# Layer 1 scores and maxima as 32-row tiles, with three buffers of queries and keys

**Profile.** One profiled execution on the slowest core, in us unless ns is written; L12 is line 12 of the kernel. 1 busy time (PEld: TensorE's weight loads), 2 busy tenths in 40 slices (PEclk: granted clock), 3 DMA queues, 4 the chain that ended last, 5 costly groups with the idle time before them and its releaser, 6 DMA issues.

```text
span 634.7 us, 8399 instructions; the slowest of 8 cores (626.1 to 634.7 us)
## 1 busy us (share of the span) xinstructions
PE 570.7 (90%) x2924; PEld 363.1 (57%) x2924; DVE 402.9 (63%) x736; ACT 367.5 (58%) x551; POOL 264.5 (42%) x217
## 2 busy tenths in 40 slices
PE   6798979999998989998889889879999997989996
PEld 5444445654554445644455344445676776878885
DVE  4747845788677837767666666866463457655554
ACT  5457836676666655663554465555656645555653
POOL 2144644456435523556410211322433445556664
PEclk7989989999999989989999799989999998999999
DMA  4224732333221111100000000000000000000000
GB/s 121 62 68 116 193 76 80 99 84 84 83 51 33 34 39 35 33 0 1 1 2 1 1 0 1 2 1 2 1 1 1 0 2 2 0 18 1 2 0 18
DMA packets 16147, 21.35 MB, mean 34 GB/s; under 512 B 2369, under 2 KB 9826, under 8 KB 16098
## 3 DMA queue, kind: packets, MB, share of 16 engines
q1 hardware_dynamic: 16098, 20.74, 12.8%
HBM read 11.79 MB, written 0.55 MB: 19 GB/s over the span
## 4 chain that ended last, share of the span: by engine, by line
PE 60%; DVE 20%; ACT 10%; issue 6%; DMA 3%; POOL 1%; SPq 0%; POOLq 0%; ACTq 0%; DVEq 0%
PE ring L1345 36%; PE O L1345 12%; PE Y L1345 9%; DVE nm L1217 3%; DVE qk L1078 2%; DVE nm L1090 2%; DVE qk L1083 2%; ACT qk L855 2%; ACT qk L860 2%; DMA qk<-qk 2%; PE Y L1443 1%; DVE st L1042 1%; DMA Pt<-wmod 1%; ACT th L965 1%; DVE th L1293 1%
## 5 line engine op out<-in xcount | busy, mean ns | idle before, releaser
L1345 PE MATMUL ring<-qk 128*128 128x512 f32 (+1 forms) x640 | 192.5, 425 | 26.0 <-ACT qk L924 8.3
L1345 PEld LDWEIGHTS ring<-qk 128*128 128x128 f32 (+1 forms) x640 | 111.2, 193 | 107.6 <-issue 65.6
L794 POOL TENSOR_TENSOR hs<-hs,th 128x512 f32<-128x512 f32 x64 | 92.5, 1445 | 106.9 <-DVE th L1293 106.8
L1345 PE MATMUL O<-Pt,V 128*64 128x512 f32 (+1 forms) x512 | 106.2, 627 | 4.9 <-ACT hs L881 2.8
L1217 DVE TENSOR_REDUCE nm<-ring 128x2 f32<-128x1024 f32 x64 | 76.9, 1221 | 37.7 <-PE ring L1345 37.4
L1090 DVE TENSOR_REDUCE nm<-ring 128x2 f32<-128x1024 f32 x64 | 75.0, 1218 | 38.9 <-PE ring L1345 38.9
L871 ACT ACTIVATE Pt<-ring 128x1024 f32<-128x1024 f32 x64 | 65.4, 1022 | 55.6 <-PE ring L1345 54.9
L1293 DVE SCALAR_TENSOR_TENSOR th<-th,ring 128x512 f32<-128x512 f32 x64 | 44.0, 688 | 80.7 <-ACT th L965 80.7
L934 ACT ACTIVATE Pt<-ring 128x1024 f32<-128x1024 f32 x64 | 65.1, 1023 | 39.6 <-PE ring L1345 39.5
L753 POOL TENSOR_TENSOR PS<-PS,Pt 128x1024 f32<-128x1024 f32 x32 | 76.3, 2384 | 27.4 <-ACT Pt L871 26.6
L962 ACT ACTIVATE hs<-ring 128x512 f32<-128x512 f32 x64 | 38.3, 598 | 72.4 <-PE ring L1345 72.4
(11 more groups left out here) (188 smaller groups left out, 711.3 us busy)
## 6 DMA issues: line engine op xcount, KB each, us to landing
qk<-qk SPq DMA_DIRECT2D x64, 128.0 KB, 2.3
wgu<-wgu SPq DMA_DIRECT2D x8, 512.0 KB, 4.1
wd<-wd SPq DMA_DIRECT2D x8, 256.0 KB, 4.2
biasd<-tabx SPq DMA_DIRECT2D x1, 2048.0 KB, 13.9
xin<-x SPq DMA_DIRECT2D x4, 256.0 KB, 4.5
Pt<-wqkv SPq DMA_DIRECT2D x1, 768.0 KB, 7.7
Pt<-wmod SPq DMA_DIRECT2D x2, 256.0 KB, 5.6
out<-acc SPq DMA_DIRECT2D x4, 128.0 KB, 1.8
```

The source lines that it names most:

```text
L794: pool.tensor_tensor(hs[:, turn(ph, n), :], hs[:, turn(ph, n), :], th[:, n % 2, :], ALU.mult).then_inc(hs_up.sem, 1)
L1345: return pe.matmul(o, lhsT, rhs, start=start, stop=stop, **k)
```

**Starting point.**

- median of 3 runs: 639.24 us (635.93 to 642.26)
- the profiled execution: 636.5 us; span of its slowest core 634.7 us
- cores: 626.1 to 634.7 us, granted clock 0.958 to 0.982
- busy, share of the span: TensorE 90%, VectorE 63%, ScalarE 58%, GpSimd 42%
- chain that ended last: TensorE 60%, VectorE 20%, ScalarE 10%, issue 6%
- masks on GpSimd: 32 of 688 ns (median), from 286.2 to 448.1 us

**Computes.**

```python
q = (x @ Wq.T).reshape(B, S, H, d).transpose(0, 2, 1, 3)     # S 512, H 16, d 8
k = (x @ Wk.T).reshape(B, S, H, d).transpose(0, 2, 1, 3)
v = (x @ Wv.T).reshape(B, S, H, d).transpose(0, 2, 1, 3)
attn = softmax(einsum('bhsd,bhtd->bhst', q, k) * E ** -0.5, axis=-1) + rel_bias
out = layernorm(einsum('bhst,bhtd->bhsd', attn, v)) * ln_gamma + ln_beta
x = x + ga * out
h = layernorm(x) * (1 + cb) + sb
x = x + gb * mixture_of_experts(h)                           # 8 experts, dense
```

**Change tried.** The weights of queries and keys get a fourth, empty copy and are laid out by head: a head owns 32 rows, of which 24 hold the three copies and row 24 a one (keys) or the negative maximum (queries). A score or maximum is a matmul over the 32 rows of its head, and the two heads of a unit lie on neighbouring strips of 32 rows. There are no masks. ScalarE writes the rounded rows with a sign for each row, VectorE adds the rests to all 128 rows, and adds the transposed maxima to the queries (before, ScalarE copied them). A unit of maxima now holds two heads of one chunk of queries. Queries and keys have three buffers; the maxima of a group are half in the group two before it and half in the group one before, its projection is early in the group two before, and its transposed maxima come in the middle of the group before. The expert weights' split halves move into the space of layer 0's weights.

```diff
+    late = (1, G)
+    def maxima1(n, s):
+        if s >= 4:
+            return [(n + 2, s - 4)] if n + 2 < len(groups) and n + 2 not in late else []
+        if n + 1 == len(groups):
+            return []
+        return [(n + 1, 2 * s), (n + 1, 2 * s + 1)] if n + 1 in late else [(n + 1, s + 4)]
...
-                if nxt:
-                    add(nxt[0], "max1", nxt[1], 2 * jc + hp)
                 if jc and not hp:
                     add(k, "pv1", g, jc - 1)
+                if nxt and (jc, hp) == (2, 0):
+                    add(nxt[0], "mt1", nxt[1])
+                for m, i in maxima1(n, 2 * jc + hp):
+                    add(groups[m][0], "max1", groups[m][1], i)
+                if n + 2 < len(groups) and (jc, hp) == ((3, 1) if n + 2 == G else (0, 1)):
+                    add(groups[n + 2][0], "proj1", groups[n + 2][1])
...
-        if n + 2 < len(groups):
-            add(groups[n + 2][0], "proj1", groups[n + 2][1])
-        if nxt:
-            add(nxt[0], "mt1", nxt[1])
...
-        w1 = sb("w1", [P, 2, 2, G, 3, QR], F32R)
+        w1 = sb("w1", [P, 2, 2, H1, 4, DH1], F32R)
...
-        nm1 = sb("nm1", [P, 2, NC, HG])
+        nm1 = sb("nm1", [P, NC, P])
...
-        X1 = [qk[:, i, 0, 0, :] for i in range(2)]
-        K1 = [qk[:, i, 2:4, :, :].rearrange("p a b n -> p (a b) n") for i in range(2)]
+        X1 = [qk[:, 0, 0, 0, :], qk[:, 1, 0, 0, :], qk[:, 0, 1, 0, :]]
+        K1 = [qk[:, 0, 2, 0, :], qk[:, 1, 2, 0, :], qk[:, 0, 1, 1, :]]
...
+        def trio(ph, g):
+            return (g if ph.first else G + g) % 3
...
-            def proj1(ph, g):
-                t = ph.k
-                pool.wait_ge(lo1_up.sem, lo1_up.at(ph.path, t, 2 * g + 1))
-                for h in range(HG):
-                    pool.tensor_scalar(K1[g % 2][0:96, h, :], as32(ks[:, :]), mask[:, h:h + 1], 1.0,
-                                       ALU.mult, ALU.mult).then_inc(km_up.sem, 1)
...
-                act.activation(X1[g % 2][0:96, :], u[0:96, 0, :], COPY).then_inc(hi1_up.sem, 1)
-                act.wait_ge(km_up.sem, km_up.at(ph.path, t, HG * g - 1))
-                act.activation(ks[:, :], u[0:96, 1, :], COPY).then_inc(hi1_up.sem, 1)
-            def mt1(ph, g):
-                act.wait_ge(mt1_ps.sem, mt1_ps.at(ph.path, ph.k, g))
-                act.activation(X1[g % 2][96:100, :], unit(ph, "mt1", g)[0:4, 0, :], COPY).then_inc(m1_up.sem, 1)
+                act.activation(X1[trio(ph, g)], u[:, 0, :], ID, scale=signq[:, 0:1]).then_inc(hi1_up.sem, 1)
+                act.activation(K1[trio(ph, g)], u[:, 1, :], ID, bias=onerow[:, 0:1], scale=signk[:, 0:1]
+                               ).then_inc(hi1_up.sem, 1)
...
-                dve.tensor_tensor(X1[g % 2][32:64, :], u[32:64, 0, :], as32(X1[g % 2][32:64, :]), ALU.subtract
-                                  ).then_inc(lo1_up.sem, 1)
+                dve.scalar_tensor_tensor(X1[trio(ph, g)], u[:, 0, :], slot[:, 1:2], as32(X1[trio(ph, g)]), ALU.mult, ALU.add
+                                         ).then_inc(lo1_up.sem, 1)
...
-                dve.tensor_reduce(nm1[:, g % 2, 2 * half:2 * half + 2, h], unit(ph, "max1", g, k)[:, :, :], X,
+                row = 2 * QR * hp + 3 * DH1
+                dve.tensor_reduce(nm1[:, c, row:row + QR + 1:QR], unit(ph, "max1", g, k)[:, :, :], X,
                                   ALU.max, negate=True).then_inc(max1_up.sem, 1)
+            def mt1(ph, g):
+                dve.wait_ge(mt1_ps.sem, mt1_ps.at(ph.path, ph.k, g))
+                dve.tensor_tensor(X1[trio(ph, g)], unit(ph, "mt1", g)[:, 0, :], as32(X1[trio(ph, g)]), ALU.add
+                                  ).then_inc(m1_up.sem, 1)
...
+            def rows1(h):
+                return slice(QR * h, QR * h + QR)
...
-                    i = split3(u[0:96, k, :], w_hi, w_lo, hT[:, 0, :], hT[:, 1, :])
+                    w_hi, w_lo = w1_rows(0, k, g), w1_rows(1, k, g)
+                    i = split3(u[:, k, :], w_hi, w_lo, hT[:, 0, :], hT[:, 1, :])
...
-                for j in range(2):
-                    c = 2 * half + j
-                    i = mm(u[:, j, :], X1[b][0:96, c * P:(c + 1) * P], K1[b][0:96, h, :])
+                for i2 in range(2):
+                    r = rows1(2 * hp + i2)
+                    i = mm(u[:, i2, :], X1[b][r, c * P:(c + 1) * P], K1[b][r, :])
...
-                    i = pe.transpose(u[0:4, 0, c * P:(c + 1) * P], nm1[:, g % 2, c, :], ident[:, :])
+                    i = pe.transpose(u[:, 0, c * P:(c + 1) * P], nm1[:, c, :], ident[:, :])
...
-                    i = mm(u[:, i2, :], K1[b][:, 2 * hp + i2, jc * P:(jc + 1) * P], X1[b][:, :])
+                    r = rows1(2 * hp + i2)
+                    i = mm(u[:, i2, :], K1[b][r, jc * P:(jc + 1) * P], X1[b][r, :])
```

More of the change, by code:

```diff
@@ L11 @@
 X = mybir.AxisListType.X
+XY = mybir.AxisListType.XY
 CORES = 8
@@ L317, in build_program @@
         rev = sb("rev", [P, E0])
-        mask = sb("mask", [96, HG])
+        slot = sb("slot", [P, 4])
+        onerow = sb("onerow", [P, 1])
+        signq = sb("signq", [P, 1])
+        signk = sb("signk", [P, 1])
         neghalf = sb("neghalf", [P, NC])
@@ L354, in build_program @@
         oh = sb("oh", [P, NC, E0])
-        ks = sb("ks", [96, S], F32R)
         rz1 = sb("rz1", [P, NC, HG])
@@ L362, in build_program @@
         acc = sb("acc", [P, NC, D])
-        ws = sb("ws", [P, 2, 2, 2, FF // 2], F32R)
         V1 = V[:, :, :].rearrange("p c (h m) -> p c h m", h=H1)
-        X1 = [qk[:, i, 0, 0, :] for i in range(2)]
-        K1 = [qk[:, i, 2:4, :, :].rearrange("p a b n -> p (a b) n") for i in range(2)]
+        X1 = [qk[:, 0, 0, 0, :], qk[:, 1, 0, 0, :], qk[:, 0, 1, 0, :]]
+        K1 = [qk[:, 0, 2, 0, :], qk[:, 1, 2, 0, :], qk[:, 0, 1, 1, :]]
         OT = [oT[:, 0:2, :].rearrange("p a n -> p (a n)")[:, 0:S + 2 * P],
@@ L385, in build_program @@
         fTs = [fT, hT]
+        ws = (w0[:, :, :].rearrange("p a n -> p (a n)")[:, 0:4 * FF]
+              .rearrange("p (q a k n) -> p q a k n", q=2, a=2, k=2))
         stage = Pt[:, :, :, :].rearrange("p a b n -> p (a b n)")
@@ L425, in build_program @@
         s_init = sem("vector_init")
+        s_slots = sem("slot_columns")
         gates_ps = signal("gates_ps", 1, 1)
@@ L465, in build_program @@
         hi1_up = signal("hi1_up", 2 * G, 0)
-        m1_up = signal("m1_up", G, 0)
         p1_up = signal("p1_up", 2 * NC * G, 0)
@@ L489, in build_program @@
         max1_up = signal("max1_up", 8 * G, 0)
+        m1_up = signal("m1_up", G, 0)
         att_up = signal("att_up", G, 0)
@@ L511, in build_program @@
         vt_up = signal("vt_up", 1, 0)
-        km_up = signal("km_up", HG * G, 0)
         g1_up = signal("g1_up", 1, 0)
@@ L692, in _ @@
             pool.memset(upper[:, :], 1.0).then_inc(s_gconst, 1)
-            pool.memset(mask[:, :], 1.0).then_inc(s_gconst, 1)
-            pool.wait_ge(s_gconst, 3)
+            pool.wait_ge(s_gconst, 2)
             pool.affine_select(out=ident[:, :], in_=ident[:, :], compare_op=ALU.not_equal, fill=1.0,
@@ L699, in _ @@
                                base=0, pattern=[[1, P]], channel_multiplier=-1).then_inc(s_gconst, 1)
[L701 to L707, removed]
             pool.memset(neghalf[:, :], -0.5).then_inc(s_gconst, 1)
@@ L711, in _ @@
             pool.memset(cs[:, 0, :], 0.0).then_inc(s_gconst, 1)
+            pool.memset(nm1[:, :, :], 0.0).then_inc(s_gconst, 1)
             pool.memset(rawt, 0.0).then_inc(s_tab, 1)
@@ L795, in gu @@
                                    ).then_inc(hs_up.sem, 1)
-            pool.wait_ge(s_gconst, 21)
+            pool.wait_ge(s_gconst, 15)
             run(pool, {"scb": scb_step, "xp": xp, "ln": ln,
                     "sum0": sum0, "v1": v1,
-                       "tv": tv_step, "proj1": proj1, "post1": post1, "gu": gu},
+                       "tv": tv_step, "post1": post1, "gu": gu},
                 [pool_a])
@@ L810, in init @@
                 if n == 0:
-                    act.wait_ge(s_gconst, 4)
+                    act.wait_ge(s_gconst, 3)
                     for i in range(2):
@@ L818, in init @@
                         act.activation(w0[:, 0, q], raw0[:, q], COPY).then_inc(s_whi, 1)
[L819 to L822, removed]
             def ht(ph, l):
@@ L917, in proj1 @@
                 u = unit(ph, "proj1", g)
-                act.activation(X1[g % 2][0:96, :], u[0:96, 0, :], COPY).then_inc(hi1_up.sem, 1)
-                act.wait_ge(km_up.sem, km_up.at(ph.path, t, HG * g - 1))
-                act.activation(ks[:, :], u[0:96, 1, :], COPY).then_inc(hi1_up.sem, 1)
-            def mt1(ph, g):
-                act.wait_ge(mt1_ps.sem, mt1_ps.at(ph.path, ph.k, g))
-                act.activation(X1[g % 2][96:100, :], unit(ph, "mt1", g)[0:4, 0, :], COPY).then_inc(m1_up.sem, 1)
+                if ph.first and g == 0:
+                    act.wait_ge(s_slots, 4)
+                act.activation(X1[trio(ph, g)], u[:, 0, :], ID, scale=signq[:, 0:1]).then_inc(hi1_up.sem, 1)
```

(67 more changed lines are left out.)

**Effect.** The edit cost 3.0% of the run time.

The change made the kernel slower: 660.19 us (median of 6 runs, 656.9 to 692.28) against 639.89 us, a ratio of 1.0304 [1.0259, 1.0349]. The profiled execution took 660.62 us; the span of its slowest core is 658.9 us.

A forecast was written before the change was run, and what follows sets the result against it. The prediction took TensorE to bound layer 1's groups: overlap (77 us to 38) and seven boundaries (7 us) give 45 us at most; 60% of it, 27 us off 639, makes 612 us, range 594 to 634.

The forecast's parts named there:

- Faster: Whole kernel: faster by over 1%, chance 0.80; within 1% 0.10, slower 0.10.
- The place: Layer 1's first groups, 300 to 320 us: TensorE bounds the kernel where the change acts, busy 17.59 of 20.00 us.
- The overlap: Layer 1's scores and maxima: 256 matmuls, about 77 us, become 38 if pairs on different 32-row strips overlap.
- The clock: Layer 1's first groups: the gain was counted from times at full clock; half clock appeared only in the slower case.
- strongest way to the other side: First batch's groups: 32-row pairs bring half clock, some 7 us in each of four groups; without overlap about 665 us.
- The maxima: First batch's groups: maxima of 1.22 us a unit and three PSUM units set the pace; 60% of 45 us arrives.
- the gain come whole between the expert matmuls: Second batch's groups, interleaved with expert matmuls: TensorE still leads and the gain comes whole.
- The boundary: Between groups: the maxima's copy, 0.59 us, moves half a group ahead; seven boundaries at about 1 us give 7 more.

**Why the prediction was wrong.**

**The cause of the outcome.** The matmuls over 32 rows bring TensorE's granted clock down between its two levels, 2.4 and 1.2 GHz. From 300 to 460 us, among layer 1's groups, its mean is 0.67 after and was 0.96 before, on the slowest core of each (0.67 to 0.77 and 0.96 to 1.00 over all eight). With the change kept whole and only the matmuls widened to 64 rows (same count, columns and reductions, and 18.8 us of waits for the maxima against 19.9) it is 0.91 and the kernel takes 638.08 us in place of 660.19; with 128 rows it is 0.97 and 631.92 us. With all scores and maxima on one 32-row strip, where nothing overlaps and TensorE hardly waits (5.7 us for maxima in 160), it is 0.64 and the time 688.88 us. Half clock reaches all that lies between: eight matmuls of the attention weights with the values, which the change left alone, take 1.87 us in place of 0.99.

**"Faster", with the likeliest 612 us: wrong.** It was 660.19 us, above the range of 594 to 634. The steps, one by one:

- *The place.* That TensorE bounds layer 1's groups, and that the change acts there, held: the stretch of the scores' exponentials went from 204.1 to 225.6 us, 21.5 of the 24.2 us between the two profiled spans.
- *The overlap.* That 256 matmuls of 0.30 us, 77 us in all, become 38 when pairs run beside each other was the mis-sized term. The two of a pair do run beside each other, but the pair holds TensorE for 0.43 us at full clock, not 0.30, and two matmuls took 0.57 before, not 0.60. 128 pairs at 0.14 us save some 18 us at full clock, not 38. The step that failed was to carry over the pace of four heads' column strips (eight matmuls in 0.99 us) to two row strips: four strips side by side hold TensorE for 0.44 us, two for 0.43, so half as many gain far less.
- *The clock.* This is the step that turned the sign. The sum took full clock for granted; from 300 to 460 us it was 0.67 on the mean. The prediction had seen half clock in the first batch's groups as its strongest way to the other side, with no overlap gained and 665 us, close to what came; it gave all slower outcomes a chance of 0.10. Where it put the half clock was in part wrong: it reached into the second batch's groups (0.52 from 440 to 460 us; their first exponential starts at 417.7 us). The row that spoke for it, a clock of 0.74 in a stretch where TensorE was busy 18.88 of 20 us with matmuls of few rows or columns, changed no term of the sum. At 0.72 us for a pair at half clock against 0.57 before, the overlap is more than eaten, by 0.15 us a pair.
- *The maxima.* That reductions of 1.22 us a unit and three PSUM units would then set the pace in the first batch was right, but the loss of 40% of the gain that was set aside for it was too small. TensorE's wait for PSUM units that VectorE has yet to reduce rose from 7.7 to 19.9 us. With the clock given back by 64 rows, that left no gain at all (ratio 1.0018 [0.9987, 1.0048]); with 64 rows and reductions over half of the keys, 0.69 us in place of 1.22, the gain came, 0.9650 [0.9563, 0.9737]. Nor did the gain come whole between the expert matmuls, as forecast: from the sixth group's first exponential to the last one it took 87.4 us before (419.3 to 506.7 us) and 90.3 after (441.0 to 531.3 us), though from 480 to 530 us, with 30 of the 32-row matmuls among 84 expert matmuls over 128 rows and no wait for maxima, the clock was 1.00.
- *The boundary.* The wait for the copied maxima, 7.2 us from 300 to 460 us, did go, as forecast. The order, the buffers and the missing masks alone, with 128-row matmuls, are worth about 1% (0.9904 [0.9855, 0.9952]), some 6 us where 7 were forecast.

The Trainium skill bears on two of these. The Trainium skill's page "TensorEngine Tiling (Array Packing)", section "PSUM Bottleneck", says that tiling hastens TensorE but not the emptying of PSUM, which may become the limit after a speedup of 4x. The waits agree: 18.8 us with pairs of 64 rows at a clock of 0.91, against 7.7 before. The Trainium skill's page "TensorE: Matmul & The Clock Gate", section "Why this matters for your kernels", says that one matmul over 32 rows takes as long as one over 128 and that the gain is in running several at once. The runs agree on the first half: at full clock six on one 32-row strip took 1.65 us and six over 128 rows 1.67. The timeline of TensorE, first with one strip, then with 128 rows:

```profile
441.15 1.65 PE L1361 MATMUL ring<-qk 32*128 32x512 f32 x6
```

```profile
399.68 1.67 PE L1361 MATMUL ring<-qk 128*128 128x512 f32 x6
```

Still open: how narrowness and idle time work together on the clock. At 32 rows, shorter reductions raised it from 0.67 to 0.85, and one wide matmul added per unit of maxima from 0.67 to 0.88, at no loss of time; both also shortened the waits for the maxima, from 19.9 to 8.8 and 7.2 us. And the wider matmuls had other numbers in their rows (several heads summed), so that the values have a part in it is not excluded.

**What to carry to other kernels.**

Before packing narrow matmuls side by side, ask what clock they leave to the stretch: price the pairs and their neighbours at half clock as well, and look in the profile for stretches where TensorE is busy and the clock is low all the same. When TensorE is made faster next to a reduction that takes as long as the matmuls did, look for the gain behind a faster reduction (more PSUM units were not tried); measure the order and the buffers without the narrow tiles first, since here they were the part that paid.

**What the runs showed of the hardware.**

- The granted clock fell with little idle time: with all scores and maxima on one 32-row strip TensorE was busy 153.56 of 160 us at a mean of 0.64; with 128 rows it was busy 142.69 us at 0.97. Busy time is itself longer at half clock, so it does not warn.
- Two 32-row matmuls on neighbouring strips, over 512 columns, start to start 0.43 us at full clock and 0.72 us at half clock; before the change two matmuls, one after the other, 0.57 us at full clock. The two 64-row halves take 0.43 us too, and four 32-column strips side by side 0.44.
- 32-row matmuls did not always bring the clock down: 30 of them among 84 matmuls over 128 rows, from 480 to 530 us and with no wait for maxima, left it at 1.00.
